# Graph layers on 100,000 nodes: the last adds to the output take 4 KB rows, two neighbouring units at a time

**Profiler page.** How to read it: one execution, slowest core, us unless ns; L and a number is a source line. 1 busy time by engine, 2 the same in 40 slices (tenths; PEclk the granted TensorE clock), 3 DMA queues, 4 the chain that set the end, 5 groups by cost and what they waited for, 6 DMA issues and landing times. The chain is left out here.

```text
span 2398.9 us, 28745 instructions
## 1 busy us (share of the span) xinstructions
PE 1496.3 (62%) x8164; PEld 1178.0 (49%) x8164; DVE 1329.5 (55%) x5383; ACT 720.2 (30%) x1817; POOL 1864.3 (78%) x1462
## 2 busy tenths in 40 slices
PE   1566666766666763333333333379899889989774
PEld 1344454544445552333232333256677777777553
DVE  3466545665666655555656565557454444554662
ACT  1435431111111111222222222146344334444542
POOL 6787877877877776788888888777787877876787
PEclk9878766888888775555555555589988888999997
DMA  7944444444544556756566666467555455555799
GB/s 278 354 95 105 84 97 86 107 92 106 108 92 105 109 112 147 212 153 173 153 170 155 167 164 159 97 153 192 122 88 95 85 95 86 98 86 92 124 233 144
DMA packets 312676, 322.25 MB, mean 134 GB/s; under 512 B 210908, under 2 KB 215266, under 8 KB 312520
## 3 DMA queue, kind: packets, MB, share of 16 engines
q1 hardware_dynamic: 177560, 229.28, 29.4%
q0 software_dynamic: 120416, 65.25, 25.8%
q10 hardware_dynamic: 14544, 25.90, 3.7%
HBM read 175.46 MB, written 144.82 MB: 134 GB/s over the span
## 5 line engine op out<-in xcount | busy, mean ns | idle before, releaser
L941 PE MATMUL bank<-h_e,same 128*128 128x64 f32 x1960 | 356.7, 362 | 425.9 <-DVE same L617 425.3
L941 PEld LDWEIGHTS bank<-h_e,same 128*128 128x128 f32 x1960 | 344.8, 274 | 433.8 <-ACT h_e L896 433.1
L449 POOL DMA_INDIRECT got<-in_x,x_rows x352 | 347.1, 986 | 116.4 <-issue 102.4
L460 POOL DMA_INDIRECT out<-sums,dst_row x196 | 318.9, 1627 | 103.5 <-issue 102.5
L460 POOL DMA_INDIRECT agg_sums<-sums,dst_row x196 | 321.9, 1642 | 74.4 <-issue 58.2
L460 POOL DMA_INDIRECT att_sums<-sums,sum_row x196 | 318.2, 1623 | 68.1 <-issue 59.0
L1038 PE MATMUL bank<-catT,w 128*128 128x512 f32 x490 | 268.1, 630 | 54.3 <-ACT catT L915 54.0
L1051 PEld LDWEIGHTS bank<-w2r,gT 128*128 128x128 f32 x1568 | 218.1, 203 | 95.4 <-issue 84.8
L449 POOL DMA_INDIRECT got<-att_sums,src_key x196 | 202.3, 1032 | 62.0 <-issue 52.4
L449 POOL DMA_INDIRECT big<-agg_sums,src_key x196 | 196.4, 1002 | 65.3 <-issue 59.9
L650 DVE SCALAR_TENSOR_TENSOR area<-work,rstd 128x512 f32<-128x512 f32 x98 | 68.0, 694 | 320.4 <-issue 283.8
(11 more groups left out here) (129 smaller groups left out, 2681.3 us busy)
## 6 DMA issues: line engine op xcount, KB each, us to landing
att_sums<-work SPq DMA_DIRECT2D x49, 552.5 KB
area<-att_sums SPq DMA_DIRECT2D x48, 544.0 KB, 4.9
agg_sums<-work SPq DMA_DIRECT2D x49, 520.0 KB, 3.1
key_row<-key_dram ACTq DMA_DIRECT2D x98, 256.0 KB, 4.7
area<-x_dram SPq DMA_DIRECT2D x97, 256.0 KB, 4.5
area<-agg_sums SPq DMA_DIRECT2D x97, 256.0 KB, 5.1
area<-in_x SPq DMA_DIRECT2D x48, 512.0 KB, 3.5
x_dram<-area SPq DMA_DIRECT2D x48, 512.0 KB, 2.9
```

The source lines that it names most:

```text
L449: pool.indirect_dma_start(out=to, out_offset=None, in_=table, in_offset=bass.IndirectOffsetOnAxis(ap=row, axis=0)).then_inc(s, 16)
L460: pool.indirect_dma_start(out=table, out_offset=bass.IndirectOffsetOnAxis(ap=row_of(j), axis=0), in_=values[:, j, :], in_offset=None, comp ...
L941: ins = T.matmul(to[:, i * width:(i + 1) * width], same[b % 2][:, pieces(j) + i * P:pieces(j) + (i + 1) * P], values[:, j, :], start=(j == ...
```

**Old kernel.**

- measured, median of 3: 2398.76 us
- profiled execution, its own time: 2400.65 us
- its span: 2398.9 us
- granted TensorE clock, mean: 0.757
- busy: TensorE / VectorE / ScalarE / GpSimd: 62% / 55% / 30% / 78%
- issue by GpSimd of the adds at the end (line 547): 74, first at 2253.7 us, last at 2389.8 us

**Task.**

```python
def _sage_conv(x, src, dst, Wl, b, Wr, n_nodes):
    msg = x[src]
    ssum = jax.ops.segment_sum(msg, dst, num_segments=n_nodes)
    cnt = jax.ops.segment_sum(jnp.ones((src.shape[0],), x.dtype), dst, num_segments=n_nodes)[:, None]
    agg = jnp.where(cnt > 0, ssum / jnp.maximum(cnt, 1), 0.0)
    return agg @ Wl + b + x @ Wr
...
h = jnp.maximum(_layernorm(x), 0.0)
x = x + attention(h, Wq, Wk, Wv, edge_index)          # x1
h = jnp.maximum(_layernorm(x), 0.0)
g = jax.nn.relu(_sage_conv(h, src, dst, W1l, b1, W1r, n))
return x + _sage_conv(g, src, dst, W2l, b2, W2r, n)
```

**Modification.** Units become the two halves (8 of 16 rows in each partition) of a chunk of 2048 nodes, so that two neighbouring units lie side by side in `out` as 4 KB rows, one for each partition. KEPT goes from 49 to 48 and LAST from 25 to 26. The final adds take two neighbouring units in one indirect DMA: 13 for LAST and 24 for KEPT, one LAST and then one or two KEPT in turn. An add of LAST waits until both of its units are computed, and the loads into either buffer wait for that one add. Loads of x1 and of the aggregate and the plain stores keep their 2 KB a partition, now at a stride of 4 KB in DRAM.

```diff
-UNIT = P * R8
-UNITS = N // UNIT
-UTAIL = (N - UNITS * UNIT) // R8
+UNITS = 2 * (FULL + 1)
 DIRECT = 24
-KEPT = ROUNDS
-LAST = UNITS + 1 - DIRECT - KEPT
+KEPT = ROUNDS - 1
+LAST = UNITS - DIRECT - KEPT
...
         def unit_of(t, u):
-            if u == UNITS:
-                return t[UNITS * UNIT:N, :].rearrange("(p r) w -> p (r w)", r=R8)
-            return t[u * UNIT:(u + 1) * UNIT, :].rearrange("(p r) w -> p (r w)", r=R8)
+            chunk = chunk_of(t)[0][u // 2] if u // 2 < FULL else chunk_of(t)[1]
+            return chunk[:, u % 2 * R8 * D:(u % 2 + 1) * R8 * D]
...
                     else:
-                        sp.wait_ge(last_out[s % NX], 16 * ((s - NX - DIRECT - KEPT) // NX + 1))
+                        sp.wait_ge(last_out[s % NX // 2], 16 * ((s - NX - DIRECT - KEPT) // NX + 1))
...
-            out8 = out.rearrange("(n r) w -> n (r w)", r=R8)
+            out16 = out.rearrange("(n r) w -> n (r w)", r=ROWS)
 
-            def add(u, of, s):
-                pool.indirect_dma_start(out=out8, out_offset=bass.IndirectOffsetOnAxis(ap=unit_row[:, u:u + 1], axis=0),
+            def add(c, of, s):
+                pool.indirect_dma_start(out=out16, out_offset=bass.IndirectOffsetOnAxis(ap=chunk_row[:, c:c + 1], axis=0),
                                         in_=of, in_offset=None, compute_op=ALU.add).then_inc(s, 16)
 
             pool.wait_ge(s_mask, 6)
             pool.wait_ge(scattered, 64 * (OUT + ROUNDS))
-            for f in range(LAST):
-                s = DIRECT + KEPT + f
-                pool.wait_ge(y_read, s + 1)
+            kept = 0
+            for f in range(LAST // 2):
+                s = DIRECT + KEPT + 2 * f
+                pool.wait_ge(y_read, s + 2)
                 after_waits()
-                add(s, xa[s % NX].rearrange("p r d -> p (r d)"), last_out[s % NX])
-                for t in range(2 * f, min(2 * f + 2, KEPT)):
-                    add(DIRECT + t, slots[:, t, :], kept_out)
+                n = s % NX
+                add(s // 2, area[:, n * HALF:(n + 2) * HALF], last_out[n // 2])
+                for t in range(kept, (KEPT // 2) * (f + 1) // (LAST // 2)):
+                    add(DIRECT // 2 + t, slots[:, 2 * t:2 * t + 2, :].rearrange("p t w -> p (t w)"), kept_out)
+                    kept = t + 1
```

More of the change, by code:

```diff
@@ L54 @@
 EDGE_FROM = DIRECT - 3
-assert UNITS * UNIT + UTAIL * R8 == N
+assert DIRECT % 2 == KEPT % 2 == LAST % 2 == NX % 2 == 0
 def pieces(j):
@@ L119, in gnn_kernel @@
         lane = sb("lane", [P, 2])
-        unit_row = sb("unit_row", [P, UNITS + 1], i32)
+        chunk_row = sb("chunk_row", [P, FULL + 1], i32)
         cnt = sb("cnt", [P, ROUNDS, TILES])
@@ L253, in gnn_kernel @@
         kept_out = sem("kept_added")
-        last_out = [sem(f"last_added{n}") for n in range(NX)]
+        last_out = [sem(f"last_added{n}") for n in range(NX // 2)]
         def chunk_of(t):
@@ L260, in unit_of @@
         def unit_of(t, u):
-            if u == UNITS:
-                return t[UNITS * UNIT:N, :].rearrange("(p r) w -> p (r w)", r=R8)
-            return t[u * UNIT:(u + 1) * UNIT, :].rearrange("(p r) w -> p (r w)", r=R8)
+            chunk = chunk_of(t)[0][u // 2] if u // 2 < FULL else chunk_of(t)[1]
+            return chunk[:, u % 2 * R8 * D:(u % 2 + 1) * R8 * D]
         def unit_rows(tile, u):
-            return tile[0:UTAIL if u == UNITS else P]
+            return tile[0:P if u // 2 < FULL else TAIL]
         def bcast(col, inner):
@@ L292, in key_row_of @@
             return flat.rearrange("(a n) -> a n", a=1).broadcast_to([P, TILES * P])
-        ALL = DIRECT + KEPT + LAST
+        ALL = UNITS
         SAGE, OUT = ROUNDS, 2 * ROUNDS
@@ L343, in _ @@
                     load_lo_row(c - FIND_FROM + 1)
-                for u in range(begun, min(DIRECT + (UNITS + 1 - DIRECT) * (c + 1) // ROUNDS, UNITS + 1)):
+                for u in range(begun, DIRECT + (UNITS - DIRECT) * (c + 1) // ROUNDS):
                     sp.dma_start(unit_of(out, u), unit_rows(b2all, u)).then_inc(s_out, 16)
                     begun = u + 1
-            assert begun == UNITS + 1
+            assert begun == UNITS
             x_chunks, x_t = chunk_of(x)
@@ L400, in store_direct @@
                 sp.wait_ge(y_read, s + 1)
-                sp.dma_start(unit_of(out, s), xa[s % NX].rearrange("p r d -> p (r d)")).then_inc(direct_out[s % NX], 16)
+                sp.dma_start(unit_of(out, s), unit_rows(xa[s % NX], s).rearrange("p r d -> p (r d)")).then_inc(direct_out[s % NX], 16)
             for s in range(X_AHEAD):
@@ L420, in _ @@
                     load_x1(s + X_AHEAD)
[L421 to L424, removed]
+            sp.wait_ge(kept_out, 16 * KEPT // 2)
+            for n in range(NX // 2):
+                sp.wait_ge(last_out[n], 16 * len([s for s in range(DIRECT + KEPT, ALL) if s % NX == 2 * n]))
+            sp.wait_ge(s_out, 16 * (UNITS + 1 - DIRECT))
         @block.gpsimd
@@ L437, in _ @@
             G_.iota(lane_i[:], pattern=[[P, 2]], base=0, channel_multiplier=1).then_inc(s_mask, 1)
-            G_.iota(unit_row[:], pattern=[[P, UNITS + 1]], base=0, channel_multiplier=1).then_inc(s_mask, 1)
+            G_.iota(chunk_row[:], pattern=[[P, FULL + 1]], base=0, channel_multiplier=1).then_inc(s_mask, 1)
             pool.wait_ge(s_plain, 2)
@@ L533, in _ @@
                 pool.wait_ge(direct_out[n], 16 * len(range(n, DIRECT, NX)))
-            pool.wait_ge(s_out, 16 * (UNITS + 2 - DIRECT))
+            pool.wait_ge(s_out, 16 * (UNITS + 1 - DIRECT))
             for i in range(ROUNDS):
@@ L551, in _ @@
             pool.wait_ge(scattered, 64 * (OUT + ROUNDS))
-            for f in range(LAST):
-                s = DIRECT + KEPT + f
-                pool.wait_ge(y_read, s + 1)
+            kept = 0
+            for f in range(LAST // 2):
+                s = DIRECT + KEPT + 2 * f
+                pool.wait_ge(y_read, s + 2)
                 after_waits()
-                add(s, xa[s % NX].rearrange("p r d -> p (r d)"), last_out[s % NX])
-                for t in range(2 * f, min(2 * f + 2, KEPT)):
-                    add(DIRECT + t, slots[:, t, :], kept_out)
+                n = s % NX
[3 more added lines that the diff above has]
+                    kept = t + 1
+            assert kept == KEPT // 2
         @block.vector
@@ L797, in _ @@
             dve.wait_ge(s_z1, 16 * ROUNDS)
-            dve.wait_ge(s_out, 16 * (UNITS + 2 - DIRECT))
+            dve.wait_ge(s_out, 16 * (UNITS + 1 - DIRECT))
             node_cat(0)
```

**Outcome.** New time over old: 1.0106, so slower.

The changed kernel takes 2422.37 us (median of 6 runs, 2418.61 to 2437.33), the kernel before 2399.79 us beside it. The ratio is 1.0106 (95% interval 1.0081 to 1.0130): 22.6 us slower. The forecast was 2380 us.

A forecast was written before the change was run, and what follows sets the result against it. With GpSimd no longer setting the end, dense work and DMA engines bound it: TensorE's pairs end near 2356 us, final adds and landing give about 2370, DMA at 10.4 us a pair gives 2380 us, range 2366 to 2397.

The forecast's parts named there:

- Cost of an issue on GpSimd: Final adds on GpSimd: an issue costs its 128 descriptors, not their bytes; 37 adds need 69 us instead of 138 us.
- Adds and loads go on together at 240 GB/s, about 10.4 us for each pair: Stretch after the last scatter: a pair of units with its 2.85 adds carries 2.5 MB, putting the end near 2380 us.
- TensorE's pace ends the units near 2356 us, the total is near 2370: Last units: first pair about 2283 us, eight more at 9.1 us; then a last add, a kept one and landing.
- 4.6 forecast: Dense work of the last units: TensorE's own need, 20.4 x 5.6 / 25 = 4.6 us a unit.
- 4 KB rows are no cheaper per byte: Final adds on the DMA engines: a line through two packet sizes gives no less time per byte at 4 KB.
- The 466 ns for a 4 KB packet: Final adds: the line's time for one 4 KB packet with read and write, holding adds at 3.7 us each.
- The forecast of the other side: Final adds at 3.7 us each, loads waiting for both halves of a pair come later: about 2408 us; slower given 0.05.

**Why the prediction of 2380 us was wrong.**

**The main cause of the slowdown: two tail units of 106 partitions.** The prediction saw the change as one of 37 adds for 74 and put the cost of the tail's loads at nothing, without a reason; it never looked at their shapes. Units as halves of a chunk replaced one tail unit (the incomplete one at the end of the nodes) of 84 partitions by two of 106. Their loads run on a small part of the DMA engines: from 2380 to 2388 us, where a tail aggregate runs alone, the DMA share is 0.16 at 36 GB/s, and other stretches have 1.0 and 210 GB/s. By itself that is short, 212 KB in 6 us. It is long where 4 KB adds keep the engines busy: from 2392 to 2400 us only 6 packets of loads moved in a us, against 142 without adds. An estimate from that: if the load has two engines, each takes one of its packets per 0.33 us, which is what one 4 KB packet of an add takes, so that the two would go in turn. A full load that stood behind the tail's took 23.8 us to land.

With only those loads split into 96 and 10 partitions the changed kernel took 2404.26 us instead of 2422.37, that is 18 of the 22.6 us (22 us by the ratios to the kernel before, 1.0012 and 1.0106); the pauses of 8.5 and 9.0 us before the last units became 2.7 and 2.3 us. With 2 KB adds in the same layout the same split gave 22.8 us (2429.62 to 2406.83; 19 us by the ratios). And with the single 2 KB adds and waits of before put back, but the two tail units left as they are, the kernel still took 2418.60 us. The adds have their part in it: with the tail units whole, but the adds that no load waits for put behind all others, the late pauses were one of 3.3 us. The Trainium skill, "DMA: Bandwidth & Descriptors", section "Why a DMA increments its semaphore by 16 and not by 1", has the rule: the largest divisor of the partitions up to 16 is the number of engines, 2 for 106, 14 for 84, 16 for 96, 10 for 10. The bandwidth seen, the two to four packets of the load under way at a time, and the cure agree with it; the trace does not name the engines.

**Cost of an issue on GpSimd: right.** The prediction took it to be that of 128 descriptors whatever their bytes. It measured 1.55 us for 4 KB rows as for 2 KB rows, and GpSimd left the path: it waited 87.1 us for VectorE's sums in the last stretch (from the first add at the end on), against 0.3 us before.

**"Adds and loads go on together at 240 GB/s, about 10.4 us for each pair": wrong, and this is, as far as the traces show, where the gain went.** Even with the tail split the kernel only equals the one before (ratio 1.0012, 0.9994 to 1.0030). Adds and dense work took turns instead of overlapping. When the last scatter is done three pairs are ready, and GpSimd gives out eight adds of 4 KB rows (three of pairs just computed, five of pairs kept in SBUF), 4.2 MB, in 15 us, faster than the engines drain them (2.5 us for an add even when nothing else runs). The first loads that those adds release come behind them, and TensorE stood for 29 us (30 us with the tail split), against 12 us before; a second burst cost it 12 to 13 us. With TensorE at work again the DMA share drops to 0.33 for a while. The cause of the pauses was shown by one run: with the adds that no load waits for put behind all others, the first pause was 18 us and the second was gone, and pairs went out at TensorE's pace, every 8.6 us but for the tail, faster than the 10.4 us that the prediction had assumed. But then their 24 adds drain alone at the end, and the total was 2440.84 us. With 2 KB adds and the tail split the pauses are 18 and 3 us, but GpSimd, with 74 adds again, waits only 0.3 us for VectorE and sets the end as before (2406.83 us). An order between the two, with 4 KB adds, was not tried.

**"TensorE's pace ends the units near 2356 us, the total is near 2370": the pace was right, the pauses were left out.** TensorE takes 4.29 us a unit where nothing holds it (4.6 forecast). The prediction let the first pair appear at 2283 us, 29 us after the first add, and then counted eight more pairs and no pause. In the changed kernel it left 35.9 us after the first add, nine more followed (8.6 us more), and 13, 8 and 9 us of pauses came among them.

**"4 KB rows are no cheaper per byte": wrong.** The 466 ns for a 4 KB packet came from a line through two mean packets, 547 bytes in 74 ns and 1812 in 214 ns. Measured alone, a 4 KB packet of the adds took 330 ns and the stream moved 210 GB/s, against 240 ns and 141 GB/s for 2 KB packets. The forecast of the other side, 2408 us by slow 4 KB packets, thus named a slower kernel for a reason that did not occur.

**Pairs.** Waiting for both halves costs little: with pairs, 2 KB adds and the tail split the last stretch took 146.7 us, against 145.2 us before, and the time was 0.34% (0.17 to 0.51%, 4 to 12 us) over that of before. This puts the cost of pairs, of the 4 KB stride of loads and of a later start of the last stretch (5.3 us in that profile) together at about 7 us; which of them it is was not tried. Slowing the 4 KB adds to one per 3.67 us left the time at 2423.07 us, with the tail units still unsplit, so the cost of the bursts in the time was not measured apart from the tail. With 2 KB adds and the tail unsplit the kernel without pairs was 11 us faster than the one with pairs (2418.60 and 2429.62 us; 7 us by the ratios to the kernel before, 1.0084 and 1.0115).

**What to carry to other kernels.**

When a change redraws the tiles, look at the ragged ones first: count partitions of every tail transfer and their divisors, since small loads with an awkward count near the end cost about 20 us here. They do so where other transfers keep the same engines busy; with the way mostly clear they cost at most about 5. And when an engine that paced a stream of transfers gets faster, ask what its pace was holding back: adds that nobody waits for should not stand in front of loads that somebody does.

**What the runs showed of the hardware.**

- A load of 106 partitions with 256-byte packets ran at 36 GB/s by itself, the DMA engines at 0.16 of their time. Beside adds of 4 KB rows that filled the engines (share 0.99) the loads' queue moved 6 packets in a us instead of 142. Split as 96 and 10 partitions the same rows no longer held up the end.
- A DMA share near 1 did not mean that no more bytes could be moved: accumulating rows of 2 KB filled the share to 1.05 at 141 GB/s, rows of 4 KB to 1.06 at 210 GB/s. The packet time of one row size was thus no measure of what another can move.
- SyncE itself was held behind bursts of 4 KB adds. The issue of one x1 load, 0.33 us in the kernel before, took 10.6 and 15.2 us in the changed kernel, with no wait for a semaphore in it, and so kept back the aggregate load behind it. The share alone does not tell: in the kernel before it was 1.14 from 2275 to 2300 us, and the issues of x1 loads stayed at 0.33 us. From the timeline of SyncE, kernel after:

```profile
2277.05 10.64 SPq L384 DMA_DIRECT2D area<-x_dram  x1
...
2318.74 15.24 SPq L384 DMA_DIRECT2D area<-x_dram  x1
```
